# A four-layer graph network: neighbourhood sums ahead of the weight products

**Profiler page.** One profiled execution on the slowest core, in us unless ns is written; L12 is line 12 of the kernel. 1 busy time (PEld: TensorE's weight loads), 2 busy tenths in 40 slices (PEclk: granted clock), 3 DMA queues, 4 the chain that ended last, 5 costly groups with the idle time before them and its releaser, 6 DMA issues. The chain is left out here.

```text
span 3338.6 us, 63568 instructions
## 1 busy us (share of the span) xinstructions
PE 3211.0 (96%) x19033; PEld 2685.1 (80%) x19033; DVE 2372.1 (71%) x4961; ACT 1667.3 (50%) x4113; POOL 1990.1 (60%) x2861
## 2 busy tenths in 40 slices
PE   8999969999999999999999999997999999999997
PEld 6777748888889888988989899885777777777775
DVE  6777655676766676767676766746777777777875
ACT  2111125555555555555555555534666666656665
POOL 4555545545555455545454545404888888888886
PEclk9999989999999999999999999998999999999998
DMA  4343310000100100000000000002111111111110
GB/s 142 120 126 120 98 59 26 26 31 25 31 28 28 31 25 31 28 28 31 25 31 31 25 31 25 29 26 95 48 48 48 56 47 47 47 55 48 47 47 29
DMA packets 85613, 160.69 MB, mean 48 GB/s; under 512 B 9648, under 2 KB 9648, under 8 KB 85552
## 3 DMA queue, kind: packets, MB, share of 16 engines
q1 hardware_dynamic: 82992, 151.59, 13.8%
q0 software_dynamic: 2560, 8.39, 0.9%
HBM read 109.61 MB, written 50.33 MB: 48 GB/s over the span
## 5 line engine op out<-in xcount | busy, mean ns | idle before, releaser
L841 POOL TENSOR_TENSOR w_first<-xd,v_row 128x512 f32<-128x512 f32 x504 | 690.9, 1379 | 629.5 <-DMA xd<-x_scratch 333.0
L1191 PE MATMUL hp<-yT_hi,big_hi 128*128 128x256 f32 x2048 | 594.7, 290 | 0.3 <-DVE yT_lo L1055 0.3
L1191 PE MATMUL hp<-yT_hi,big_lo 128*128 128x256 f32 x2048 | 579.7, 283 | 0.0
L1191 PE MATMUL hp<-yT_lo,big_hi 128*128 128x256 f32 x2048 | 579.6, 283 | 0.0
L1205 PE MATMUL wop<-big_hi,hT_hi 128*128 128x512 f32 x1024 | 424.1, 414 | 0.0
L1205 PE MATMUL wop<-big_hi,hT_lo 128*128 128x512 f32 x1024 | 401.9, 392 | 0.0
L1205 PE MATMUL wop<-big_lo,hT_hi 128*128 128x512 f32 x1024 | 400.4, 391 | 0.0
L1191 PEld LDWEIGHTS hp<-yT_hi,big_hi 128*128 128x128 f32 x2048 | 392.7, 192 | 7.7 <-DVE yT_lo L1055 1.0
L1191 PEld LDWEIGHTS hp<-yT_lo,big_hi 128*128 128x128 f32 x2048 | 392.9, 192 | 2.8
L1191 PEld LDWEIGHTS hp<-yT_hi,big_lo 128*128 128x128 f32 x2048 | 392.8, 192 | 0.0
L890 ACT ACTIVATE w_first<-w_first 128x512 f32<-128x512 f32 x504 | 316.7, 628 | 134.4 <-POOL w_first L841 133.7
(11 more groups left out here) (198 smaller groups left out, 8052.1 us busy)
## 6 DMA issues: line engine op xcount, KB each, us to landing
xt<-in_x SPq DMA_DIRECT2D x64, 256.0 KB, 2.8
x_scratch<-x SPq DMA_DIRECT2D x64, 256.0 KB, 2.0
xa<-x_scratch SPq DMA_DIRECT2D x64, 256.0 KB, 2.7
att_scratch<-attT SPq DMA_DIRECT2D x64, 256.0 KB, 2.0
att<-att_scratch SPq DMA_DIRECT2D x64, 256.0 KB, 2.7
x1r<-x_scratch SPq DMA_DIRECT2D x64, 256.0 KB, 2.9
out<-res SPq DMA_DIRECT2D x64, 256.0 KB, 2.0
xd<-x_scratch SPq DMA_DIRECT2D x63, 256.0 KB, 2.7
```

The lines of the kernel that those rows point to most:

```text
L841: nc.gpsimd.tensor_tensor(terms[:, k % TR, :], xd[:], v_row[:, k, :], ALU.mult).then_inc(terms_ready, 1)
L1191: ins = nc.tensor.matmul(hp[half][:, s * 2 * P:(s + 1) * 2 * P], a, b, start=c == 0 and i == 0, stop=c == KC - 1 and i == 2)
```

**Old kernel.**

| what | value |
|---|---|
| time, median of 3 | 3347.15 us |
| profiled execution | 3340.33 us |
| its span | 3338.6 us, mean granted clock 0.986 |
| busy over the span | TensorE 96%, weight loads 80%, VectorE 71%, GpSimd 60%, ScalarE 50% |
| 200 to 300 us (layer 0) | TensorE 100.00 us, VectorE 78.81, GpSimd 56.38, ScalarE 17.05 |
| 1000 to 1200 us (layer 1) | TensorE 199.67 us, VectorE 140.22, GpSimd 104.34, ScalarE 109.89 |
| 2200 to 2300 us (into the last stage) | TensorE 73.76 us, granted clock 0.83 |
| 2600 to 2800 us (last stage) | TensorE 193.28 us, VectorE 159.07, GpSimd 169.63, ScalarE 121.75 |

**Task.**

```python
# layer 0
deg = a.sum(axis=1)
out = deg[None, :, None] * (x @ Wi.T + b) + einsum('ij,bjo->bio', a, x @ Wj.T)
# layer 1: graph attention with 4 heads, elu, one more attention on the 2048 features, elu, then
ffn = maximum(out @ w1 + b1, 0) @ w2 + b2          # y = ffn + out, normalised, times gamma plus beta
# layers 2 and 3 (own W, a_src, a_dst each)
Wh = einsum('bnd,de->bne', x, W)
logits = leaky_relu((Wh @ a_src)[:, :, None] + (Wh @ a_dst)[:, None, :], 0.2)
attn = softmax(where(adj == 0, -inf, logits))
out = einsum('bnm,bmd->bnd', attn, Wh)
```

**Modification.** In layers 2 and 3 the product with the probabilities comes first and takes `x` itself: four fp32 products write the aggregated, already transposed tile (`agg`), which is split and then multiplied by W; the transposes of `x` and the copy of `wh` go. The two layers follow the feed-forward at larger distances (2 and 3 steps for layer 2, 4 and 5 for layer 3, two more steps at the end), and their probabilities are scaled on ScalarE instead of GpSimd. Layer 0 multiplies each graph of `x` by the pair (diagonal of deg, A transposed) with eight products of 64 rows, whose output is split and multiplied by both halves of the weights into one sum. The split of `att` and the sum with `b2` move into layer 1, which stores three arrays of `att` where it stored one; the last stage loads all three.

```diff
-                def turn_x(t, r):
+                def mix_x(t, r):
+                    b = r % 2
                     pe.wait_ge(loaded[r % XR], count(t, r % XR))
-                    ge(pe, xT_lo_ready, t - 1)
+                    ge(pe, xT_lo_ready, 2 * (t - 1))
                     for c in range(KC):
-                        ins = nc.tensor.transpose(turn[r % 2][:, c, :], xt[r % XR][:, c * P:(c + 1) * P], ident[:])
-                    ins.then_inc(xT_done, 1)
+                        for g in range(2):
+                            own = slice(g * NODES, (g + 1) * NODES)
+                            ins = nc.tensor.matmul(mixed[b][:, g, c], xt[r % XR][own, c * P:(c + 1) * P],
+                                                   mix[own, :, :], start=True, stop=True)
+                    ins.then_inc(mixed_done, 1)
 
                 def products(t, r):
                     b = r % 2
-                    pe.wait_ge(xT_hi_ready, t + 1)
-                    pe.wait_ge(xT_lo_ready, t + 1)
-                    ge(pe, wj_ready, t)
-                    for part in range(2):
+                    pe.wait_ge(xT_lo_ready, 2 * t + 2)
+                    ge(pe, z_ready, t - 1)
+                    for part in range(4):
                         if isinstance(t, int) and t == 0:
                             pe.wait_ge(w0_lo_ready, part + 1)
-                        chunks = [(c, KC + c) for c in range(2 * part, 2 * part + 2)]
-                        ins = product(nc, wj_psum[:], xT[b], w0, chunks, first=part == 0, last=part == 1)
-                    ins.then_inc(wj_done, 1)
-                    ge(pe, own_ready, t - 1)
-                    for part in range(2):
-                        if isinstance(t, int) and t == 0:
-                            pe.wait_ge(w0_lo_ready, part + 3)
-                        chunks = [(c, c) for c in range(2 * part, 2 * part + 2)]
-                        ins = product(nc, wi_psum[b][:], xT[b], w0, chunks, first=part == 0, last=part == 1)
-                    ins.then_inc(wi_done, 1)
-                    pe.wait_ge(wj_ready, t + 1)
-                    ge(pe, z_ready, t - 1)
-                    nc.tensor.matmul(nb_psum[b][:], adj_T[:], wj[:], start=True, stop=True).then_inc(nb_done, 1)
+                        first = (2 * part + KC) % (2 * KC)
+                        ins = product(nc, out_psum[b][:], xT[b], w0, [(c, c) for c in range(first, first + 2)],
+                                      first=part == 0, last=part == 3)
+                    ins.then_inc(out_done, 1)
...
-                    dve.wait_ge(wi_done, t + 1)
-                    ge(dve, x1_ready, t)
-                    nc.vector.scalar_tensor_tensor(z[:], wi_psum[b][:], deg[:], xb[:], ALU.mult, ALU.add
-                                                   ).then_inc(own_ready, 1)
-                    dve.wait_ge(own_ready, t + 1)
-                    dve.wait_ge(nb_done, t + 1)
-                    nc.vector.tensor_tensor(z[:], nb_psum[b][:], z[:], ALU.add).then_inc(z_ready, 1)
+                    dve.wait_ge(out_done, t + 1)
+                    nc.vector.tensor_tensor(z[:], out_psum[b][:], z[:], ALU.add).then_inc(z_ready, 1)
...
+                def split_att(s, j):
+                    pool.wait_ge(att_hi_made, s + 1)
+                    nc.gpsimd.tensor_tensor(who[j][:].bitcast(F32R), attT[:], att_hi[:].bitcast(F32), ALU.subtract
+                                            ).then_inc(att_lo_made, 1)
+                    if isinstance(s, int) and s == 0:
+                        pool.wait_ge(b2_loaded, 16)
+                    pool.wait_ge(att_lo_made, s + 1)
+                    nc.gpsimd.tensor_tensor(attT[:].rearrange("p (c n) -> p c n", c=KC),
+                                            attT[:].rearrange("p (c n) -> p c n", c=KC),
+                                            b2_col[:, :, None].to_broadcast([P, KC, P]), ALU.add
+                                            ).then_inc(att_b2_made, 1)
...
+                    ge(act, att_lo_stored, 16 * (2 * (m - 1) + j + 1))
...
+                def split_att(s, pairs_done):
+                    act.wait_ge(att_ready, s + 1)
+                    act.wait_ge(ao_.f_ready, 2 * pairs_done)
+                    ge(act, att_hi_stored, 16 * s)
+                    nc.scalar.copy(att_hi[:], attT[:]).then_inc(att_hi_made, 1)
...
-                for n in range(stop * R, T + 4):
+                for n in range(stop * R, T + 6):
...
+                def load_split(t, b):
+                    for part, source in ((0, att_hi_rows), (1, att_lo_rows)):
+                        sp.dma_start(attS[b][part][:].bitcast(F32).rearrange("p c n -> p (c n)"), rows(source, t)
+                                     ).then_inc(attS_loaded[b], 16)
...
+                def agg_hi(g, t):
+                    act.wait_ge(g.agg_done, t + 1)
                     ge(act, g.sums_done, t)
-                    nc.scalar.copy(g.wh[:], bank_a[:]).then_inc(g.wh_ready, 1)
+                    nc.scalar.copy(g.aggS[0][:], g.agg[:]).then_inc(g.agg_hi_ready, 1)
...
+                def prob(g, t):
+                    act.wait_ge(g.att.gated, t + 1)
+                    ge(act, g.att.turned_done, t)
+                    nc.scalar.activation(g.att.prob[:, 0, :, :],
+                                         g.att.ex[:, 0, None, :].to_broadcast([P, 2, NODES]),
+                                         ACT.Identity, scale=g.att.inv[:]).then_inc(g.att.prob_ready, 1)
...
                     if live(n, 0):
                         dve.wait_ge(h1_done, n + 1)
                         ge(dve, h1T_done, n)
                         nc.vector.tensor_tensor(h1[:], bank_b[:], b1_row[:], ALU.add).then_inc(h1_ready, 1)
                     if live(n, 3):
-                        x_lo(g3, n - 3)
-                    if live(n, 4):
-                        residual(g3, n - 4, x3[r % 2][:])
+                        residual(g2, n - 3, x2[(r - 3) % R][:])
+                        stats(g2, n - 3)
+                        g2.norm.dve_mean(nc, dve, n - 3, g2.x_ready)
                     if live(n, 0):
                         dve.wait_ge(h1T_hi_ready, n + 1)
                         nc.vector.scalar_tensor_tensor(h1T[1][:], turn_h[:], 0.0, h1T[0][:].bitcast(F32),
                                                        ALU.max, ALU.subtract).then_inc(h1T_lo_ready, 1)
                     if live(n, 4):
-                        stats(g3, n - 4)
-                    if live(n, 1):
-                        x_lo(g2, n - 1)
-                    if live(n, 4):
-                        g3.norm.dve_mean(nc, dve, n - 4, g3.x_ready)
-                    if live(n, 3):
-                        scores(g3, n - 3)
-                        leaky(g3, n - 3)
-                    if live(n, 3):
-                        peak(g3, n - 3)
-                        g3.att.dve_after_exp(nc, dve, n - 3, gate)
+                        after_exp(g3, n - 4)
+                    if live(n, 5):
+                        residual(g3, n - 5, x3[(r - 5) % R][:])
+                        stats(g3, n - 5)
+                        g3.norm.dve_mean(nc, dve, n - 5, g3.x_ready)
+                    if live(n, 2):
+                        agg_lo(g2, n - 2)
 
                 weights_lo(0)
                 weights_lo(1)
...
-                def turn_x(g, t, x, ready):
-                    pe.wait_ge(ready, t + 1)
-                    ge(pe, g.xT_lo_ready, t)
+                def aggregate(g, t, x):
+                    pe.wait_ge(g.att.turned_ready, 2 * t + 2)
+                    ge(pe, g.agg_lo_ready, t)
                     for c in range(KC):
-                        ins = nc.tensor.transpose(g.turn[:, c, :], x[:, c * P:(c + 1) * P], ident[:])
-                    ins.then_inc(g.xT_done, 1)
-
-                def project(g, t):
-                    pe.wait_ge(g.xT_lo_ready, t + 1)
-                    if isinstance(t, int) and t == 0:
-                        pe.wait_ge(w_lo_parts, g.q + KC)
-                    product(nc, bank_a[:], g.xT, (w_hi, w_lo),
-                            [(c, g.q + c) for c in range(KC)]).then_inc(g.wh_done, 1)
+                        ins = nc.tensor.matmul(g.agg[:, c, :], x[:, c * P:(c + 1) * P], g.att.turned[:, 0, :],
+                                               start=True, stop=True)
+                    ins.then_inc(g.agg_done, 1)
+
+                def project(g, t, part):
+                    if part == 0:
+                        pe.wait_ge(g.agg_lo_ready, t + 1)
+                        ge(pe, g.z_ready, t)
+                        if isinstance(t, int) and t == 0:
+                            pe.wait_ge(w_lo_parts, g.q + KC)
+                            pe.wait_ge(g.v_ready, 2)
+                    ins = product(nc, g.sums[:], g.aggS, (w_hi, w_lo),
+                                  [(c, g.q + c) for c in range(2 * part, 2 * part + 2)],
+                                  first=part == 0, last=part == 1)
+                    if part == 1:
```

(145 more changed lines are left out.)

314 lines of the change are left out of this document (143 added, 171 removed).

**Forecast.** The prediction took TensorE to set the pace nearly everywhere. Its terms, -41 (last stage) - 7 (layer 0) + 8 (drain) + 3 (layer 1) = -37 us, gave 3310 us, range 3278 to 3338.

**Outcome.** Change in run time: -2.8%.

The kernel takes 3250.74 us after the change (3247.55 to 3253.52) against 3346.52 us before in the same runs: ratio 0.9716, 95% interval 0.9698 to 0.9734, so 96 us less. The forecast was 3310 us with a range of 3278 to 3338; the direction was right and the gain was two and a half times as large.

The account below looks back on a forecast made before the run.

Parts of the forecast that it names:

- Start and drain: Two more drain steps cost perhaps 8 us; layer 1's added cast, GpSimd passes and stores cost 3 us.
- the saved work: Last stage: four fp32 products replace transposes and the full fp32 product, gaining 0.64 us a tile, 41 us over 64 tiles.
- the wait for `h1` stays about 0.5 us: Last stage: TensorE's wait for VectorE's `h1` stays about 0.5 us a tile, hidden behind six split products of about 0.23 us.
- Layer 0: 7 us forecast: Layer 0: eight products of 64 rows at 1.10 us replace 1.21 us, gaining 0.11 us a tile, 7 us in all.
- The rival: Last stage: new in-order chains make TensorE wait about 1 us more per tile, 64 us, giving 3375 us; chance of slower 0.09.

**Why the prediction was right and wrong.**

**The main cause of the 96 us.** It has two parts of nearly equal size, both in the last stage, where a tile went from 15.98 to 14.38 us. Read from start to start on TensorE's timeline, stops took 0.77 us a tile before and nothing after, some 49 us over 64 tiles; and the matmuls themselves take 0.83 us a tile less, some 53 us. Start and drain took about 8 us back. That the order alone, apart from the saved work, gains this much was shown by giving the new kernel three extra split products in each step: with 0.68 of the 0.83 us put back it took 3289.72 us, 52 us less than the old kernel's 3341.70 us on that chip, with TensorE busy 200.00 of 200 us. Without the extra products it was 38 us faster still.

**The step that failed: "the wait for `h1` stays about 0.5 us".** The sum gave this step nothing to gain, and it was worth some 49 us. It was wrong in its reason and in its size. The forecast reasoned that the wait lasted as long as `h1` needed, less what TensorE had to do meanwhile. But `h1` was late for another cause: VectorE stood in a 128x1 multiplication by `gate` that lasted 1.12 us beside a product of GpSimd, and 0.21 us as the tensor_scalar that the change put in its place. The trace before showed this already: VectorE's `h1` never waited for its product. That instruction alone, replaced in the old kernel, gave 3321.11 us, 20.6 us less; with `h1` moved ahead of it the old kernel took 3321.70 us. And the stops cost 0.77 us a tile, not the 0.54 us of idle time between records: in a step whose idle column shows 0.61 us, the record of the last matmul covers 0.16 us more of it, and the transposes after it take 0.06 us longer.

**The rest of the waits.** The instruction explains 20.6 of the 52 us. With it out of the way the old order still stopped for 0.36 us a tile, some 23 us, because the low part of layer 3's `x` came late; with that chain shortened as well the kernel took 3320.09 us and TensorE waited for layer 2's `x`. So removing one wait brought out the next, and of the remaining 31 us these stops are the larger part; some 10 us (0.15 us a tile) are matrix work that the three extra products don't put back. Why the new order has none of these stops was not taken apart: the aggregation split into parts with other products between, the larger distances, and the helper work taken off VectorE and GpSimd came together.

**The term of the saved work was too small.** The forecast set two groups of transposes and two fp32 products of 512 columns (1.21 us a pair) against two aggregations at 0.89 us: 0.64 us a tile, 41 us. Measured, the four old groups took 2.51 us instead of 2.42, since the transposes ahead of an fp32 product occupy 0.44 us and not 0.35, and the two aggregations 1.68 us (0.81 and 0.87) instead of 1.78. That makes 0.83 us a tile, some 53 us.

**Layer 0: 7 us forecast, nothing measured.** The eight 64-row products cost the 1.09 us of their price, but the split product ahead of them takes 0.33 us instead of 0.23, which the price left out, and a tile takes 6.89 us as before. With the old layer 0 put back the new kernel took 3251.32 us, against 3250.74 on another chip.

**Start and drain: 11 us forecast, about 8 measured, but elsewhere.** The forecast gave 8 us to two more drain steps and 3 us to the work moved into layer 1. The drain took 2.4 us more, and the first five steps of the last stage gained 6.8 us beyond their share: layers 2 and 3 join later there, so the work at the end is work left out at the start. The forecast counted only the end. The last stage started 12.3 us later in the profiled run. Of this, 8.4 us lie between the last product of layer 1 and the first of the last stage (8.5 us before, 16.9 after): TensorE's wait there went from 8.1 us for a split weight to 16.5 us for the load of `att`. Whether the two new loads and stores hold it back was not tested. The other 3.9 us are no more than runs differ by: the old kernel with nothing but the other gate instruction ended layer 1 5.5 us later than the old kernel did. Layer 1 carried the extra cast, passes and stores with TensorE at 199.19 of 200 us. That the total of these terms came close is luck.

**The rival.** The way to slower, new chains that hold TensorE up by 1 us a tile, did not come: each of the last 58 steps takes 14.38 us, with TensorE busy throughout.

**What to carry to other kernels.**

Before a wait is taken as fixed, look at the engine that is waited for: if it did not itself wait for its input, it was late with other work in its order, and that work, not the missing filler, is the price. Count the loss of a stop in a stream of matmuls from start to start, against the same instructions in an unbroken stream; the idle column gave about two thirds of it here. In an order with several chains of nearly equal length one fix gives only the distance to the next (20.6 us, then nothing). In the new order, with at least six split products between the steps compared here, the same slow instruction cost nothing. Read the time of a tile from steps that are alike, without those that fill the pipeline, and price a group of matmuls with the ones before and behind it.

**What the runs showed of the hardware.**

A tensor_tensor of VectorE with one element per partition and both inputs in SBUF lasted from 0.16 to 1.31 us in the kernel before:

```profile
L151 DVE TENSOR_TENSOR g_inv<-g_inv,gate x101: 158/816/1306, 2400.6 to 3199.7; 128x1 f32<-128x1 f32 x101
```

Of all its 128 executions 106 started while GpSimd worked on a 128x512 tensor_tensor; these lasted 0.52 to 1.31 us and ended 0.01 to 0.02 us behind it every time. The five that started while GpSimd did nothing lasted 0.16 us. As a tensor_scalar, with nothing else in that kernel changed, it lasted 0.21 to 0.22 us all 128 times, 100 of them beside such a product of GpSimd. The Trainium skill, page "SBUF — State Buffer", section "SBUF: two separate sides", has the rule that VectorE and GpSimd share a port pair as an exclusive lock, held for the whole instruction, and that a VectorE instruction with two SBUF inputs needs it against a GpSimd one that reads SBUF; this trace agrees, with 1.12 us for a 128x1 product that started 0.17 us behind `g_terms`.

Four fp32 transposes occupied TensorE for 0.35 us ahead of a split product and 0.44 us ahead of an fp32 product or of other transposes of this kind; four fp32 products of the same 128x128 shape took 0.81 to 0.89 us. A matmul ahead of products of 64 rows took 0.33 us to the next start, where it takes 0.23 us ahead of its like.
